# Down projection of a top-2 expert layer: high and low parts of the last 48 activations in one stationary tile

### What is the reference?

```python
# hidden_states: 4096 tokens x 256; w1: 8 x 352 x 256; w2: 8 x 256 x 176
topw, sel = jax.lax.top_k(softmax(x @ gate_w.T), 2)
topw = topw / jnp.sum(topw, axis=-1, keepdims=True)
gate_up = jnp.einsum('th,eoh->eto', x, w1)
g, u = jnp.split(gate_up, 2, axis=-1)
act = jax.nn.silu(g) * u
expert_out = jnp.einsum('eti,ehi->eth', act, w2)
out = jnp.einsum('eth,te->th', expert_out, combine)      # combine: topw at the two chosen experts
```

### What was edited?

The second stationary tile of the down product now holds the high parts of the last 48 activations in rows 0 to 47 and their low parts in rows 64 to 111. The matching rows of `w2` are put at both places on the host. Two matmuls, with the high and with the low part of those weights, then stand in place of three (they also add the product of both low parts). To have the 48 activations in both places of the transposed tile, the multiply before the transposes writes them twice, in a second VectorE instruction that reads its operands twice (2 x 48 columns); the first one is cut to 128 columns. The subtraction that makes the low parts is split into one for the first tile and one, in place, for rows 64 to 127 of the second.

```diff
             dve.wait_ge(F["silu_ready"], m + 1)
             need(dve, F["act_transposed"], m - 1)
-            dve.scalar_tensor_tensor(act_u[:, p, 0:FI], silu_g[:, p, :], hs[:, r, D + 1:D + 2], bank[:, 2 + p, FI:2 * FI],
+            weight = hs[:, r, D + 1:D + 2]
+            dve.scalar_tensor_tensor(act_u[:, p, 0:FA], silu_g[:, p, 0:FA], weight, bank[:, 2 + p, FI:FI + FA],
+                                     ALU.mult, ALU.mult)
+            twice = [P, 2, FB]
+            dve.scalar_tensor_tensor(act_u[:, p, P:2 * P].rearrange("p (u n) -> p u n", u=2)[:, :, 0:FB],
+                                     silu_g[:, p, FA:FI].unsqueeze(1).to_broadcast(twice), weight,
+                                     bank[:, 2 + p, FI + FA:2 * FI].unsqueeze(1).to_broadcast(twice),
                                      ALU.mult, ALU.mult).then_inc(F["act_ready"], 1)
 
         def au_lo(m, p):
             dve.wait_ge(F["au_h_ready"], m + 1)
             need(dve, F["y_done"], m - 1)
-            dve.tensor_tensor(au_l[:, p, :, :], bank[:, 4 + p, 0:2 * P].rearrange("p (n m) -> p n m", n=2),
-                              au_h[:, p, :, :].bitcast(F32), ALU.subtract).then_inc(F["au_l_ready"], 1)
+            low = slice(P // 2, P)
+            dve.tensor_tensor(au_l[:, p, 0, :], bank[:, 4 + p, 0:P], au_h[:, p, 0, :].bitcast(F32), ALU.subtract)
+            dve.tensor_tensor(au_h[low, p, 1, :], bank[low, 4 + p, P:2 * P], au_h[low, p, 1, :].bitcast(F32), ALU.subtract
+                              ).then_inc(F["au_l_ready"], 1)
...
-            for n in range(2):
-                w_h, w_l = (t[:, 2 * KC * FI + n * D:][:, bass.ds(w, D)] for t in (we_h, we_l))
-                ins = three(bank[:, 6 + p, 0:D], au_h[:, p, n, :], au_l[:, p, n, :], w_h, w_l, n == 0, n == 1)
-            ins.then_inc(F["y_done"], 1)
+            (w_h, w_l), (v_h, v_l) = ([t[:, 2 * KC * FI + n * D:][:, bass.ds(w, D)] for t in (we_h, we_l)] for n in range(2))
+            y = bank[:, 6 + p, 0:D]
+            three(y, au_h[:, p, 0, :], au_l[:, p, 0, :], w_h, w_l, True, False)
+            pe.matmul(y, au_h[:, p, 1, :], v_h, start=False, stop=False)
+            pe.matmul(y, au_h[:, p, 1, :], v_l, start=False, stop=True).then_inc(F["y_done"], 1)
...
-    w2b[:FB] = w2[FA:]
+    for low in (0, P // 2):
+        w2b[low:low + FB] = w2[FA:]
```

### What does the profiler show before the change?

How to read it: one execution, slowest core, us unless ns; L and a number is a source line. 1 busy time by engine, 2 the same in 40 slices (tenths; PEclk the granted TensorE clock), 3 DMA queues, 4 the chain that set the end, 5 groups by cost and what they waited for, 6 DMA issues and landing times.

```text
span 597.5 us, 17335 instructions
## 1 busy us (share of the span) xinstructions
PE 493.4 (83%) x4720; PEld 450.9 (75%) x4721; DVE 383.6 (64%) x1140; ACT 329.7 (55%) x998; POOL 304.3 (51%) x531
## 2 busy tenths in 40 slices
PE   2489999999999999999999981499999999999100
PEld 2479998888898888889889770398989898988100
DVE  7257887778787777878877865144545444544265
ACT  5457786767677676766776531245555555555000
POOL 7534456666766666676667546134434343444100
PEclk9779999999999999999999995599999999999755
DMA  6133232222221222222121103423333333331598
GB/s 197 46 101 113 56 121 77 66 68 73 64 61 60 75 64 66 72 66 72 55 86 57 49 35 124 134 72 112 113 102 116 99 115 106 111 100 53 157 381 305
DMA packets 55650, 59.80 MB, mean 100 GB/s; under 512 B 7855, under 2 KB 51258, under 8 KB 55610
## 3 DMA queue, kind: packets, MB, share of 16 engines
q1 hardware_dynamic: 44154, 37.73, 21.8%
q0 software_dynamic: 6528, 16.86, 7.6%
q10 hardware_dynamic: 4928, 4.72, 2.3%
HBM read 32.60 MB, written 23.27 MB: 94 GB/s over the span
## 4 chain that ended last, share of the span: by engine, by line
PE 61%; DVE 9%; issue 8%; POOL 6%; ACT 6%; SPq 5%; another core or an unknown queue 2%; DMA 2%; POOLq 0%; ACTq 0%; DVEq 0%
PE bank L1085 11%; PE bank L1087 10%; PE bank L1086 10%; PE bank L1144 6%; SPq L369 4%; PE bank L1297 3%; PE bank L1116 3%; PE bank L1315 3%; PE bank L1100 2%; ACT qp_h L551 2%; PE bank L1093 2%; PE bank L1109 2%; DMA we_l<-expert_out 1%; DVE qp_l L825 1%
## 5 line engine op out<-in xcount | busy, mean ns | idle before, releaser
L514 POOL DMA_INDIRECT expert_out<-probs,late x72 | 70.0, 972 | 111.3 <-ACT probs L734 110.7
L444 POOL DMA_INDIRECT sorted_rows<-row,place_i x64 | 65.8, 1028 | 44.1 <-issue 31.2
L551 ACT CAST qp_h<-bank 32x256 f16<-32x256 f32 x128 | 46.4, 363 | 40.0 <-PE bank L1116 37.6
L1050 DVE SCALAR_TENSOR_TENSOR probs<-xn,late,bank 128x176 f32<-128x176 f32 x72 | 28.6, 398 | 57.9 <-ACT xn L722 47.1
L825 DVE TENSOR_TENSOR qp_l<-bank,qp_h 32x256 f16<-32x256 f32 x128 | 53.7, 419 | 18.5 <-ACT qp_h L551 15.5
L1144 PE MATMUL bank<-v_bd,probs 128*64 128x34 f32 x1024 | 60.5, 225 | 1.3 <-issue 0.5
L1144 PEld LDWEIGHTS bank<-v_bd,probs 128*64 128x64 f32 x1024 | 56.2, 137 | 5.4 <-issue 1.7
L722 ACT ACTIVATE xn<-bank 128x176 f32<-128x176 f32 x72 | 22.9, 317 | 63.8 <-issue 38.9
L1043 DVE TENSOR_TENSOR xt_l<-bank,xt_h 128x256 fp32r<-128x256 f32 x72 | 30.6, 424 | 41.0 <-ACT xt_h L716 40.9
L1085 PE MATMUL bank<-we_h,xt_h 128*128 x144 | 54.0, 375 | 0.1
L1087 PE MATMUL bank<-we_h,xt_l 128*128 x144 | 47.2, 328 | 0.0
(11 more groups left out here) (183 smaller groups left out, 1682.2 us busy)
## 6 DMA issues: line engine op xcount, KB each, us to landing
late<-sorted_rows SPq DMA_DIRECT2D x72, 129.0 KB
we_f<-w_exp SPq DMA_DIRECT2D x32, 152.0 KB, 2.3
v_bd<-v_sb SPq DMA_DIRECT2D x128, 34.0 KB, 1.9
ctx_in<-ctx_t SPq DMA_DIRECT2D x32, 128.0 KB, 2.1
we_h<-expert_out SPq DMA_DIRECT2D x16, 256.0 KB, 6.1
we_l<-expert_out SPq DMA_DIRECT2D x16, 256.0 KB, 9.2
x<-x SPq DMA_DIRECT2D x3, 1024.0 KB, 5.7
out<-we_h ACTq DMA_DIRECT2D x8, 256.0 KB, 6.3
```

The costliest lines, as they stand in the source:

```text
L444: pool.indirect_dma_start(sorted_rows, bass.IndirectOffsetOnAxis(ap=place_i[:, t.slot // 2, k, t.par:t.par + 1], axis=0), row[:, k, t.slot ...
L514: pool.indirect_dma_start(expert_out, bass.IndirectOffsetOnAxis(ap=hs[:, r, D:D + 1].bitcast(U32), axis=0), y_sb[:, r % YRING, :], None, b ...
L551: act.copy(q_part(qp_h, t, g), q_bank(g)).then_inc(S["q_h_ready"], 1)
```

### How fast was the old version?

| what | value |
|---|---|
| time, median of 3 | 599.51 us (597.37 to 600.02) |
| profiled execution | time 599.32 us, span 597.5 us |
| expert stage, first to last matmul | about 384 to 554 us of the span |
| busy share of the span: TensorE, VectorE, ScalarE, GpSimd | 83%, 64%, 55%, 51% |
| granted TensorE clock from 390 to 550 us | 1.00 |
| busy share in 450 to 460 us: TensorE, VectorE, ScalarE | 10.00, 5.05, 4.99 us of 10 |

### Faster or slower?

Run time went up by 1.6%.

The changed kernel took 609.45 us (median of 9 runs, 606.25 to 610.87) against 599.56 us for the kernel before (10 runs). The ratio is 1.0161, with a 95% interval of 1.0141 to 1.0181: slower by about 9.7 us by the ratio (9.9 by the medians).

The account below looks back on a forecast made before the run. The prediction took an inter-engine round trip to bound the expert stage: nothing for the removed matmul or split subtraction, plus 60 to 72 slots x 0.18 = 11 to 13 us for the multiplies, giving 610.5 us, range 604 to 617.

Parts of the forecast that it names:

- What sets the pace: Expert stage: a 2.25 us round trip between engines, not the matmul count; removing one down matmul (0.12 us) counts close to nothing.
- The rival: Expert stage: TensorE's matmul queue sets the pace, longer multiply fits slack, 8.6 us come off, about 591 us; chance of faster 0.06.
- What the multiply costs: VectorE multiply before the transposes: two instructions, about 0.35 and 0.32 us, overlapping 0.09, add 0.18 us on the round trip.
- What the split subtraction costs: VectorE subtraction making the low part: splitting it counts nothing, as only the next turn's down matmuls want its result.
- How many slots pay: Expert stage's 72 slots: 60 to 72 pay 0.18 us each; the first slot or two of each twelve may hide it.
- the prediction's sum: Expert stage total: 60 to 72 slots x 0.18 = 11 to 13 us slower, a little less if some slack is left.

### Why was the prediction right in direction and size, and where a step missed?

The change took one of the six down matmuls out of each slot, replaced one VectorE multiply by two and split one subtraction; the kernel went from 599.56 to 609.45 us. The main cause of the measured outcome: the two multiplies stand in place of one on the round trip that sets the pace of the expert stage. That made the period of an undisturbed slot 2.43 us in place of 2.25 or 2.26, in 55 of 71 periods, and the profiled span 606.6 us in place of 597.5. With the two multiplies alone, six matmuls and the single subtraction kept, the kernel took 1.0189 (1.0159 to 1.0218) of the time before, as much as the whole change within the intervals (1.0161, 1.0141 to 1.0181). With the multiply alone put back to one instruction in the changed kernel, the ratio was 1.0002 (0.9985 to 1.0019).

- **What sets the pace.** The prediction said that a round trip does (transposes, gate-up product, SiLU, multiply, next transposes) and not TensorE's matmuls, and so counted close to nothing for the matmul removed. This held: with five matmuls in place of six and nothing else changed, the ratio was 0.9979 (0.9949 to 1.001) and the period stayed at 2.25 us. The rival, that the matmul queue sets the pace, wanted about 591 us, 0.986. The removed 0.12 us turned up as waiting, mostly ahead of the next transpose's weight load: 0.26 us in an undisturbed turn and 0.22 as a mean, in place of 0.13. TensorE's work is not all off the round trip: from the first transpose to SiLU it is 1.45 of the 2.25 us, for two transposes and six gate-up matmuls. What a matmul less among those would give was not tried.

  The reason that the prediction gave, that the work shortened already ends before the multiply does, was close. In the kernel before, where the multiply ends at 456.21 us:

```profile
455.85 0.29 PE L1087 MATMUL bank<-we_h,at_l 128*128 x1
455.87 0.25 PEld L1297 LDWEIGHTS bank<-ident,late 128*128 128x128 f32 x2
455.97 0.38 PE L1297 MATMUL bank<-ident,late 128*128 128x128 f32 x2
```

  The last down matmul ends at 456.14 and the rows' weight loads at 456.12, but the modelled end of the rows' transposes, 456.35, lies behind the multiply's. The profile's own chain of releasers sides with TensorE: from 450 to 475 us of the kernel before it runs through TensorE alone, but for 2% of "issue", and never through the multiply. The kernel with five matmuls decided against that reading. The busy shares invite it too, as the kernel before shows in this stretch (start and end us, length; busy us of TensorE's matmuls, its weight loads, VectorE, ScalarE, GpSimd; granted clock, DMA share, GB/s):

```profile
450.00:460.00 10.00, 10.00 (x72) 9.44 (x71) 5.05 (x13) 4.99 (x18) 4.24 (x5) 1.00 0.38 123
```

  Matmuls were busy for all of 10 us, weight loads for 9.44, VectorE for 5.05, and yet VectorE's instruction was the one that counted. In the changed kernel:

```profile
450.00:460.00 10.00, 9.25 (x64) 8.29 (x63) 5.96 (x20) 5.18 (x18) 4.15 (x5) 1.00 0.32 105
```

  The granted clock was 1.00 in both, the upper level of 2.4 GHz, so the extra idle time of TensorE cost no clock in this stretch. The Trainium skill, page "Perfetto Trace Analysis", section "Identifying the Most-Contended Engine", judges how near TensorE is to its roofline by the busy share of weight loads, beside the share of peak FLOPs, and says to optimise the most contended engine first. Here that share was 94% and removing a weight load with its matmul gave nothing; the order of starts decided.

- **What the multiply costs.** The prediction had 0.35 and 0.32 us for the two instructions, an overlap of 0.09 us, and so 0.18 us more per slot. The means measured are 348 and 308 ns; the second starts 0.26 us after the first; from the multiply's start to the next transpose it is 0.62 us in place of 0.44, 0.18 more in the turn shown, and 0.17 in the median periods. This step held. The estimate of 1.03 ns a column held as well: 348 ns for 128 columns against 398 for 176 is 1.04 ns each. With the 176 columns merely split into 128 and 48, the ratio was 1.0138 (1.0109 to 1.0168) and the period 2.38 us, so most of the loss is the second instruction and not the doubled columns.

- **What the split subtraction costs.** The prediction counted nothing, since its result is wanted only by the down matmuls of the next turn. This held: the changed kernel with one multiply keeps the split subtraction and is not told apart from the kernel before, although the two halves take 283 and 295 ns where one instruction took 418.

- **How many slots pay: the step that missed.** The prediction had 60 to 72 slots, because "the first slot or two of each twelve may hide the growth". A ring of twelve slots is the body of the kernel's loop. Counted by the loop's turns the place was right, the number was not: in each ring from the third on it is the first three turns, where TensorE waits ahead of the transposes of the loaded rows for something that the trace does not name; the periods that end there (2.45, 2.81 and 2.59 us in one ring) are close to those of before (2.45, 2.77, 2.59). Two more in the second ring, and two while the stage fills, did not grow either. Counted over the whole stage, 55 of 71 periods grew, together by 9.48 us (55 of 0.17 each), the others changed by -0.23 us, and the span grew by 9.1 us; the prediction's sum gave 11 to 13. The forecast of 610.5 us, 11 more than before, took the low end of that sum, and was still about 1.3 us too much in its growth; that it came so near the 609.45 measured is in part owed to this choice.

What the wait in these turns is was not tried, and its cause stays open. With five matmuls in place of six and nothing else changed it grew by about as much as the matmul had taken, 0.47 us in place of 0.36 ahead of the rows of slot 36, and the three periods stayed (2.44, 2.77, 2.59 us). In the kernel's code the loop jumps back ahead of the first of these turns, and in the first two the place of the down product's weights is read anew (`weights_of(i - 3)`). The wait of the first turn is missing where the loop is entered and not jumped back to, at the second ring: the period there was 2.25 us before and 2.42 after. Neither the jump nor the reads were tried alone.

### What carries over to other kernels?

Follow one item of a pipelined loop from a start to the same start of the next item and add up the pieces; if they fill the period with no wait between them but the hand-over (0.04 us here, from the multiply to the transpose), look first at what lies on that chain. A TensorE busy for all of the time is no proof of the contrary, and neither is a chain inferred from modelled matmul ends; a kernel with one matmul less decides it. Before moving work from TensorE to the engine that feeds it, price the extra instruction on the chain: here a second small VectorE instruction cost 0.12 us by itself, as much as the matmul that it was to save, and the matmul was off the chain. Work that is wanted only a turn later could be split here at no measured cost, as the subtraction was.

### What did the runs show of the hardware?

The multiplies on VectorE overlap in the records with what follows them, and the distance of their starts is smaller than their duration: 0.26 us for a multiply of 128 columns that takes 0.35, 0.22 or 0.23 for one of 96 that takes 0.30 or 0.31, 0.17 or 0.18 for one of 48 that takes 0.26. An earlier instruction therefore adds its distance to a chain, and only the last adds its whole duration: 0.26 + 0.31 - 0.40 is the 0.17 us of this change. The Trainium skill, page "Perfetto Trace Analysis", section "Optimizing Scalar/DVE Operations", gives about 125 ns of overhead on PSUM operands as engine-busy time, with a profiled latency of about twice that, since the write-acknowledgement half overlaps with the next instruction. By that page, with one column per cycle at the 0.96 GHz of the Trainium skill, page "VectorE: DVE Perf Modes", section "Specifications", the distances would be an estimated 0.26, 0.23 and 0.18 us; the traces agree. What a duration adds to its distance is smaller here than the second 125 ns: 0.08 to 0.09 us (348, 308 and 258 ns against 0.26, 0.225 and 0.175).

The second half of the changed kernel's split subtraction, which works on partitions 64 to 127, did not overlap with the first: it started at 458.44 us, where the first half, started at 458.15, had taken 0.28. The Trainium skill, page "VectorE: DVE Perf Modes", section "Two Vector instructions with no wait between them", has as a model that an instruction whose operands start in another quadrant of partitions than those of the last one that used the same memory is held until all earlier ones have finished; the trace agrees with it, with 0.29 us between the two starts, but no run here tried the same instruction on partitions 0 to 63.
